# Attention values on TensorE: four half-width matmuls per pair of heads, or three full-width ones

### What does this kernel compute?

```python
q = _ln((x @ Wq + bq).reshape(b, s1, H, HD), qn_w, qn_b)
kv = jnp.concatenate([y_main @ Wk + bk, y_main @ Wv + bv], axis=-1)
kv = kv.reshape(b, s2, H, 2 * HD)
k = _ln(kv[..., :HD], kn_w, kn_b)
v = kv[..., HD:]
ctx = _attn(qT, k.transpose(0, 2, 1, 3), v.transpose(0, 2, 1, 3))   # softmax(q k^T / sqrt(HD)) v
...
return ctx @ Wo + bo
```

### Which lines change?

`v` keeps its size but is laid out by pair of heads: 64 columns of the high parts of both heads, two of ones, 64 of the low parts. The weights of a matmul are now the full 128 columns of a pair (64 queries of each head), and each set of three matmuls gives every query row the products with the values of both heads; of a row's 64 value columns only the 32 of its own head are used. High x low is added into the same 64 columns in PSUM by a matmul of its own. At the end of a half batch VectorE scales the needed 32 columns, once for each half of the partitions, in place of a copy, an addition and a scaling on all 128.

```diff
--- before.py
+++ after.py
@@ -36,7 +36,7 @@
 TPAIRS = -(-KT // 2)
 UNITS = 2 * TPAIRS
 OW = 65
-VLO = 33
+VW = 130
 CHUNKS = 4
 PER = KT // CHUNKS
 WIDEST = MAIN - (CHUNKS - 1) * PER * P + 1
@@ -108,7 +108,7 @@
         yl = sb("yl", [P, 2, KC, WIDEST], F16)
         khl = sb("khl", [P, 2, 2, D], F16)
         kk = sb("kk", [P, 2, 2 * GROUPS, KCOLS], F16)
-        v = sb("v", [P, 2, KT, H, OW], F16)
+        v = sb("v", [P, 2, KT, PAIRS, VW], F16)
         q0 = sb("q0", [P, 2, GROUPS, S])
         q1 = sb("q1", [P, GROUPS, S])
         qm = sb("qm", [P, GROUPS, 2, S], F16)
@@ -151,7 +151,7 @@
         qm_done, sm_done, mx_done, mxx_done = sem("qm_done"), sem("sm_done"), sem("mx_done"), sem("mxx_done")
         tb_done, q1_done, qh_done, ql_done = sem("tb_done"), sem("q1_done"), sem("qh_done"), sem("ql_done")
         s_done, e_done, lo_done, pv_done = sem("s_done"), sem("e_done"), sem("lo_done"), sem("pv_done")
-        rl_done, os_done, o_done = sem("rl_done"), sem("os_done"), sem("o_done")
+        rl_done, o_done = sem("rl_done"), sem("o_done")
         low_done = sem("low_done")
 
         ident, fall, mask, ob = env.ident, env.fall, env.parity_mask[:, :], env.ob
@@ -289,7 +289,7 @@
             def _(pool):
                 pool.memset(eps[:, :], HEAD_EPS).then_inc(const_ok, 1)
                 pool.memset(one[:, :], 1.0).then_inc(const_ok, 1)
-                pool.memset(v[:, :, :, :, HD:VLO], 1.0).then_inc(ones_ok, 1)
+                pool.memset(v[:, :, :, :, 64:66], 1.0).then_inc(ones_ok, 1)
                 pool.wait_ge(const_ok, 2)
 
                 def newton_step(at, p):
@@ -397,7 +397,7 @@
                     act.wait_ge(v_done, n + 1)
                     if i == 0 and at.nb >= 2:
                         act.wait_ge(pv_done, 2 + (at.nb - 1) * UNITS)
-                    act.activation(v[0:r, at.nbp, i, :, 0:HD], ps_v[0:r, :].rearrange("p (h d) -> p h d", d=HD),
+                    act.activation(v[0:r, at.nbp, i, :, 0:64], ps_v[0:r, :].rearrange("p (a d) -> p a d", d=64),
                                    ACT.Copy, scale=1.0 / WSCALE).then_inc(vh_done, 1)
 
                 def q_high(at):
@@ -479,9 +479,9 @@
                 def v_low(at, i):
                     n, r = at.nb * KT + i, rows(i)
                     dve.wait_ge(vh_done, n + 1)
-                    dve.scalar_tensor_tensor(out=v[0:r, at.nbp, i, :, VLO:OW],
-                                             in0=ps_v[0:r, :].rearrange("p (h d) -> p h d", d=HD), scalar=1.0 / WSCALE,
-                                             in1=v[0:r, at.nbp, i, :, 0:HD], op0=ALU.mult, op1=ALU.subtract)\
+                    dve.scalar_tensor_tensor(out=v[0:r, at.nbp, i, :, 66:130],
+                                             in0=ps_v[0:r, :].rearrange("p (a d) -> p a d", d=64), scalar=1.0 / WSCALE,
+                                             in1=v[0:r, at.nbp, i, :, 0:64], op0=ALU.mult, op1=ALU.subtract)\
                        .then_inc(vl_done, 1)
 
                 def maximum(at, m):
@@ -523,15 +523,14 @@
                     n = 2 * at.b + half
                     dve.wait_ge(pv_done, at.b * UNITS + TPAIRS * (half + 1) + 2)
                     o3 = ps_o[:, 0:4 * OW].rearrange("p (a d) -> p a d", d=OW)
-                    dve.reciprocal(rl[:, half, :], o3[:, :, HD]).then_inc(rl_done, 1)
-                    osum = ob[:, at.b, half * P:half * P + P].rearrange("p (a d) -> p a d", d=HD)
-                    dve.tensor_copy(osum, o3[:, :, VLO:OW]).then_inc(os_done, 1)
-                    dve.wait_ge(os_done, 2 * n + 1)
-                    dve.tensor_tensor(osum, o3[:, :, 0:HD], osum, ALU.add).then_inc(os_done, 1)
+                    dve.reciprocal(rl[:, half, :], o3[:, :, 64]).then_inc(rl_done, 1)
                     dve.wait_ge(rl_done, n + 1)
-                    dve.wait_ge(os_done, 2 * n + 2)
-                    dve.tensor_tensor(osum, osum, rl[:, half, :].unsqueeze(2).broadcast_to([P, 4, HD]), ALU.mult)\
-                       .then_inc(o_done, 1)
+                    for par in range(2):
+                        q = slice(64 * par, 64 * par + 64)
+                        t = dve.tensor_tensor(ob[q, at.b, half * P:half * P + P].rearrange("p (a d) -> p a d", d=HD),
+                                              o3[q, :, HD * par:HD * par + HD],
+                                              rl[q, half, :].unsqueeze(2).broadcast_to([64, 4, HD]), ALU.mult)
+                    t.then_inc(o_done, 1)
 
                 def low(at, j):
 
@@ -667,19 +666,18 @@
                     for i in tiles_of(j):
                         k = slice(0, rows(i))
                         for gl in range(2):
-                            col = ((i % 2) * 2 + gl) * P
+                            col = slice(((i % 2) * 2 + gl) * P, ((i % 2) * 2 + gl + 1) * P)
                             for r in range(2):
                                 a = 2 * gl + r
                                 pair = 4 * half + a
                                 first = i == 0 and a == 0
                                 last = i == KT - 1 and a == 3
-                                for part, w in ((high, OW), (rest, HD + 1)):
-                                    for par in range(2):
-                                        q = slice(64 * par, 64 * par + 64)
-                                        t = pe.matmul(ps_o[q, a * OW:a * OW + w], part[k, r, col + 64 * par:col + 64 * par + 64],
-                                                      v[k, at.bp, i, 2 * pair + par, 0:w],
-                                                      start=first and part is high, stop=last and part is rest,
-                                                      skip_group_check=True)
+                                pe.matmul(ps_o[:, a * OW:a * OW + OW], high[k, r, col], v[k, at.bp, i, pair, 0:OW],
+                                          start=first, stop=False, skip_group_check=True)
+                                pe.matmul(ps_o[:, a * OW:a * OW + 64], high[k, r, col], v[k, at.bp, i, pair, 66:130],
+                                          start=False, stop=False, skip_group_check=True)
+                                t = pe.matmul(ps_o[:, a * OW:a * OW + OW], rest[k, r, col], v[k, at.bp, i, pair, 0:OW],
+                                              start=False, stop=last, skip_group_check=True)
                     t.then_inc(pv_done, 1)
 
                 def step(kind, i, at):
```

### What does the profiler show before the change?

The page is one execution under the profiler, slowest core; times in us unless marked ns, Lnnn a source line. Parts: engine busy times, 40 slices in busy tenths (PEclk is TensorE's granted clock), DMA queues, the critical chain, the costliest instruction groups (busy, mean ns, idle before and its releaser), DMA issues. The chain is left out here.

```text
span 3151.6 us, 93459 instructions
## 1 busy us (share of the span) xinstructions
PE 2849.7 (90%) x37417; PEld 1671.5 (53%) x37417; DVE 2582.3 (82%) x4146; ACT 2277.6 (72%) x4155; POOL 1619.4 (51%) x2006
## 2 busy tenths in 40 slices
PE   7799999999999878789996789999999999977889
PEld 3245555555555556577773325555555555544546
DVE  6699999999999756768875689999999999967752
ACT  5478998998998755346664459989988998973431
POOL 1256776776777542212223327767776776742210
PEclk9899999999999889889998889999999999989989
DMA  3344454444444343348894434444444454421020
GB/s 123 96 83 81 90 89 81 85 89 81 88 84 87 65 142 138 115 182 298 301 304 146 118 75 85 90 81 89 84 85 83 90 88 80 76 79 23 1 73 27
DMA packets 542712, 328.88 MB, mean 104 GB/s; under 512 B 459381, under 2 KB 504565, under 8 KB 536522
## 3 DMA queue, kind: packets, MB, share of 16 engines
q1 hardware_dynamic: 534314, 295.63, 40.2%
q0 software_dynamic: 7680, 25.17, 2.6%
q10 hardware_dynamic: 288, 2.10, 0.2%
HBM read 181.86 MB, written 36.09 MB: 69 GB/s over the span
## 5 line engine op out<-in xcount | busy, mean ns | idle before, releaser
L335 POOL TENSOR_TENSOR a_elo<-a_e 128x1024 f16<-128x1024 f32 x428 | 852.8, 1996 | 281.2 <-ACT a_e L422 279.7
L592 PE MATMUL a_ps_k<-l_wk,a_yh 128*128 128x512 f16 (+1 forms) x1664 | 573.9, 386 | 40.0 <-POOL a_yl L317 34.1
L592 PE MATMUL a_ps_v<-l_wv,a_yh 128*128 128x512 f16 (+1 forms) x1664 | 570.1, 384 | 16.7 <-DVE a_v L482 13.1
L493 DVE TENSOR_REDUCE a_mx<-a_ps_m 128x2 f32<-128x1024 f32 x384 | 467.7, 1218 | 5.8 <-PE a_ps_m L618 5.6
L420 ACT ACTIVATE a_e<-a_ps_t 128x1024 f32<-128x1024 f32 x428 | 410.7, 959 | 16.3 <-PE a_ps_t L652 14.9
L422 ACT ACTIVATE a_e<-a_ps_t 128x1024 f16<-128x1024 f32 x428 | 412.9, 965 | 0.0
L652 PE MATMUL a_ps_t<-a_qb,a_kk 64*128 64x128 f16 (+1 forms) x9672 | 349.2, 218 | 23.9 <-DVE a_qb L517 20.2
L652 PEld LDWEIGHTS a_ps_t<-a_qb,a_kk 64*128 64x128 f16 (+1 forms) x9672 | 282.2, 95 | 108.0 <-DVE a_qb L517 35.4
L467 DVE TENSOR_TENSOR a_ps_h<-a_kc,a_ps_h 128x512 f32<-128x512 f32 (+1 forms) x416 | 285.6, 687 | 63.5 <-ACT a_ps_h L384 61.4
L452 DVE SCALAR_TENSOR_TENSOR a_kc<-a_ps_k,l_bk 128x512 f32<-128x512 f32 (+1 forms) x416 | 283.8, 682 | 59.8 <-PE a_ps_k L592 55.3
L679 PEld LDWEIGHTS a_ps_o<-a_v,a_e 128*64 128x64 f16 (+1 forms) x6480 | 228.4, 112 | 172.7 <-issue 149.8
(11 more groups left out here) (415 smaller groups left out, 5299.2 us busy)
## 6 DMA issues: line engine op xcount, KB each, us to landing
l_land<-in_ctx SPq DMA_DIRECT2D x96, 384.0 KB, 3.8
l_ob<-in_m_w SPq DMA_DIRECT2D x32, 1024.0 KB, 13.1
f_w<-in_m_w SPq DMA_DIRECT2D x32, 512.0 KB, 13.3
eo_dram<-f_e_eo SPq DMA_DIRECT2D x32, 512.0 KB, 4.5
l_land<-in_ctx SPq DMA_DIRECT2D x32, 433.0 KB, 3.9
a_kk<-a_khl SPq DMA_TRANSPOSE x416, 3.1
qs_dram<-p_q SPq DMA_DIRECT2D x32, 128.0 KB, 2.3
dca_dram<-p_od SPq DMA_DIRECT2D x16, 256.0 KB, 2.4
```

Of the source, the lines that this page charges most:

```text
L335: pool.tensor_tensor(rest[0:r, :, 0:w], full[0:r, :, 0:w], high[0:r, :, 0:w], ALU.subtract)\
L493: dve.tensor_reduce(mx[:, g, :, c], ps_m[:, :, :], AX.X, ALU.max).then_inc(mx_done, 1)
L592: m = pe.matmul(out[0:r, :], part[:, n % 2, c, cols], w[:, wpart, c, :], start=(c == 0 and a == 0), stop=(c == KC - 1 and a == 2))
```

### How long did it take before?

| what | value |
|---|---|
| median of 3 runs | 3153.47 us (3150.55 to 3156.95) |
| profiled execution, its own time | 3153.47 us |
| its span in the profile | 3151.6 us |
| TensorE matmul busy | 2849.7 us (90%), 37417 instructions |
| TensorE weight load busy | 1671.5 us (53%), 37417 instructions |
| VectorE busy | 2582.3 us (82%) |
| ScalarE busy | 2277.6 us (72%) |
| GpSimd busy | 1619.4 us (51%) |

### Did it help?

Change in run time: +0.77%.

The changed kernel takes 3177.22 us (median, 3173.36 to 3183.03) against 3152.3 us of the kernel before on the same chip: a ratio of 1.0077, 95% interval 1.0057 to 1.0096, so about 25 us slower. The direction of the prediction held, and its range just held, 2 us above the lower end; its size did not: 68 us were forecast.

The account below looks back on a forecast made before the run. The prediction took TensorE, with 3% idle time, to bound the kernel: 3153 us plus 83 us of added value matmul time, less 15 us absorbed in its waits, gives about 3221 us, range 3175 to 3262.

Parts of the forecast that it names:

- TensorE is the engine with the least slack: First attention stage: TensorE busy 388.0 of 400 us, VectorE 375.0; only its 3% idle time absorbs extra work.
- 30 ns for a full-width matmul of 64 or 65 columns, 83 us more TensorE time: Value step: three full-width matmuls cost about 90 ns against 65 for four old; 3,328 sets add 83 us.
- The two short runs of full-width matmuls: Trace before: eight 128x64 matmuls give 30 ns a step, 41 of 128x32 about 25 ns.
- What the change of shape costs: Value calls: the forecast priced a call of eight sets at 0.20 us more, with no term for weight shapes.
- 15 us absorbed by TensorE's waits: Attention: TensorE's idle time, about 3% of some 2,600 us, may absorb part of the 83 us; 15 taken away.
- The shorter ending on VectorE: VectorE's last steps lose one 260 ns operation 64 times, 17 us, mostly off TensorE's path.
- The way to the other side: Value step: full-width sets cost 75 ns, hidden in waits, and VectorE's shorter ending is felt: about 3145 us; faster 0.11.

Follow-up runs that it names:

- more pairs: The kernel before with 6 more pairs of half-width 32-column matmuls in each full value call, 3 in one-tile calls: 3200.59 us, ratio 1.0132.

### Why the prediction had the direction and missed the size

The main cause of the measured 25 us (ratio 1.0077) is that TensorE's value step became longer: for two context tiles and four pairs of heads, 24 matmuls on weights of 128*128 (rows * columns) start 30 ns apart and take 0.70 us a call from first to last start, where 16 pairs on weights of 128*64 took 0.50. That is 2.56 us a batch, 82 us over 32 batches. Two things gave most of it back, saved changes of the weights' shape at the borders of the calls and waits that took up added time, and only a part of the second was forecast: 3221 us against the measured 3177.2. The forecast range, 3175 to 3262 us, held by 2 us, for want of both.

- **That TensorE is the engine with the least slack, so that longer calls slow the kernel: right.** Adding about as much half-width work to the kernel before (2.47 us a batch) made it 1.3% slower.
- **30 ns for a full-width matmul of 64 or 65 columns, 83 us more TensorE time: right.** The two short runs of full-width matmuls elsewhere in the program were a sound price: 2.56 us a batch is 82 us. The Trainium skill, "TensorE: Matmul & The Clock Gate", section "Back-to-back issue gap", gives N / 2.4 + 2.5 ns for N columns at 2.4 GHz as the gap of isolated matmuls, which would be 29.6 ns for 65, and says that it comes out too short at small N where each matmul has a weight load of its own. Here each has one, and the trace is close to the formula all the same: 30.4 ns, at a granted clock of 1.00.
- **What the change of shape costs: not in the sum at all. This step failed.** The forecast compared the insides of the calls and not their borders. Where a projection with 128*128 weights is followed by value matmuls on 128*64 weights, the first of them starts 309 ns after the last projection matmul, and with 128*128 weights 216 ns. The saving is 93 ns, 9 times a batch, and about 0.2 us more on the ways out of the calls: 1.04 us a batch, 33 us in all. It hangs on the weights and not on the new layout or ending: the changed kernel with its matmuls cut to half width has the 309 ns back and takes 3227.1 us; with only the first matmul of each call cut into a half-width pair it takes 3243.5 us, with 309 ns into the pair and 150 ns from it to the next full-width matmul. Nor is it the half width as such: in the changed kernel the two calls a batch whose weights are 49*128 (the short context tile of 49 rows) start 312 ns after a projection too. So what counts is how the shape differs from the neighbour's. The Trainium skill says in "TensorEngine Tiling (Array Packing)", section "Key Properties", that changing the tiling mode drains the TensorE; the traces fit that, at 93 ns between projection and value matmuls, but show only the later start.
- **15 us absorbed by TensorE's waits: the term was too small.** The 15 us had no working behind it: the forecast spoke of 3% idle time in some 2,600 us of attention, where the two attentions last about 1,900 us and 3% of them is 57 us. With about the same time added to the kernel before and no shape saved, 1.05 of 2.47 us a batch vanished in waits, 34 us in all; in the changed kernel 0.77 of 1.52 us, 25 us. Of the waits listed in the profile, the one that shrank most is the one for the maxima that VectorE takes from scores: TensorE spent 3.5 us in it from 600 to 1000 us of the kernel before and 1.1 with more pairs, and in the changed kernel it is no longer listed. A floor seems to lie just under the kernel before: with one of the three full-width matmuls left out, TensorE had about 1.6 us a batch less to do and the batch was only 0.12 us shorter (3145.1 us), since TensorE then waited for the others (16.1 us idle in 400, against 12.0; 4.5 us of it for those maxima). Which single wait on VectorE, ScalarE or GpSimd sets the floor was not isolated.
- **The shorter ending on VectorE, one operation less and 17 us of its time, is mostly off the path: right.** Put alone into the kernel before (the low products computed but not added), it gave 3151.0 against 3153.7 us, 60.51 against 60.55 us a batch.
- **The way to the other side, full-width sets no dearer than the old: did not come.** Three full-width matmuls cost about 91 ns against 63 ns for the four half-width ones. A better rival was there to be read from the trace of the kernel before: the 93 ns at the borders.

The sum as it came out, a batch: 2.56 within the calls, less 1.04 at their borders, less 0.77 taken up by waits, 0.75 us; times 32 is 24 us. The 0.77 is what is left over, not a measurement of its own. The two givebacks are not independent. Had no shape been saved, the run with more pairs suggests about 1.5 us a batch, 48 us; so the shapes are worth some 24 us of the 58 us given back and the waits the other 34. This split is an estimate, worked out from two different kernels.

### What carries over to other kernels?

Price a matmul change at its borders as well as inside: read the step from the last matmul of the neighbour to the first of the changed group, since value matmuls followed a projection 93 ns sooner here where both had 128*128 weights. Look at each kind of border by itself: the short last tile kept its cost. Half-width pairs won 0.20 us inside a call of 16 pairs here (0.50 us against 0.70) and gave 0.09 us of it back at a border with full-width work; a shorter group would give back a larger share. With engines at 97%, 94% and 90% busy here, neither more nor less TensorE work was passed on in full: test the floor by taking work away before counting on a gain.

### What did the runs show of the hardware?

- Pairs of half-width matmuls start about 32 ns apart whether they stream 65, 33 or 32 columns (each of six added pairs of 32 columns lengthened a call by 31.6 ns); so the 33-column pair was no cheaper, and with full width 64 or 65 columns take 30.4 ns a step. The 32 columns that a narrower pair saves bring nothing.
- One half-width pair ahead of 23 full-width matmuls costs more than all of them at half width: 0.83 us against 0.76 us from first to last start of a call, since it adds a change of shape inside.
- Not every difference in the printed shape costs. From 128*128 weights to 128*64 or 49*128, and from 128*49 to 128*128, the next matmul starts 309 to 312 ns after one of 512 columns, against 216 with the same shape. But from 49*128 value weights to 64*128 score weights the step is 17 ns, where from 49*64 it was 113, and in the changed kernel a score matmul even starts between the last value matmuls of that call.
